# Score shift carried in channel 0, and value turns moved from VectorE to the transfer queue

## The diff under test

The normalized input of a token sums to zero over its channels, so the first column of each weight can be subtracted from all its columns; channel 0 of the weights is then zero and channel 0 of the input free. It holds 1.0 (`xf`), and the negated row maximum is put into row 0 of the projected `qkh` by eight transfers of 2 KB per iteration, in two halves. The matmul with the selector is dropped. The transposes of `pvT` and `v` become 16 and 32 transfers of 32 KB between SBUF tensors, issued from the sync queue in the order of the steps; `v` and the mask are double, so the copy `masko` goes. The first values step moves from after two score steps to after four; some other steps move too.

```diff
-BETWEEN = {0: ["v", "blocks", "keep"], 1: ["xT", "aT"], 2: ["low", "gate", "pv0"], 3: [("qk", 0), "omix1"],
+BETWEEN = {0: ["mT1", "blocks"], 1: ["xT", "aT"], 2: ["low", "gate", "pv0"], 3: [("qk", 0)],
...
-AFTER = {2: [("top", 0), "omix0", "pv1", ("top", 1)], 3: [("top", 2), ("qk", 1)],
-         4: [("shift", 0), ("top", 3), "mix", "res", ("qk", 3)],
-         5: [("shift", 2), "pvT", ("qk", 5)], 6: [("shift", 4)],
-         7: [("shift", 6), "vmix1", "stats"], 8: ["vmix2", "mT", "vmix3", "denT", "normalize", "weights"]}
+AFTER = {2: [("top", 0), "pv1", ("top", 1)], 3: [("top", 2), "omix0", ("qk", 1)],
+         4: [("shift", 0), ("top", 3), "mix", "omix1", ("qk", 3)],
+         5: [("shift", 2), "pvT", "res", ("qk", 5)], 6: ["mT0", ("shift", 4)],
+         7: [("shift", 6), "vmix1", "vmix2", "stats"], 8: ["vmix3", "denT", "normalize", "weights"]}
+VALUES_AT = {3: 0, 4: 1, 6: 2, 8: 3}
...
# the sync queue, in the order of FFN_ORDER
+                        if attend is not None and what == "weights":
...
+                        elif front is not None and what == "pvT":
+                            n = front + phase * B
+                            all_moved(sp, jobs, ("pv0", "pv1"), i)
+                            if n:
+                                sp.wait_ge(vmix_done, n)
+                            for n_e in range(NT * E):
+                                sp.dma_start(pvT[2 * n_e::32, :, :], pv[:, n_e // E, n_e % E, :]).then_inc(pvT_in, 16)
+                        elif front is not None and what in ("vmix0", "vmix1", "vmix2", "vmix3"):
+                            j, n = int(what[4]), front + phase * B
+                            moved(sp, jobs, what, i)
+                            for l in range(8 * j, 8 * j + 8):
+                                sp.dma_start(v_of[n % 2][l::32, :, :], vm[:, l, :]).then_inc(v_in, 16)
+                        elif (what == "mT0" and front is not None) or (what == "mT1" and attend is not None):
+                            half = int(what[2])
+                            moved(sp, jobs, what, i)
+                            for k in range(4):
+                                sp.dma_start(qkh[0:1, 4 * half + k, :, :].bitcast(F32), nmT[k:k + 1, half, :, :].bitcast(F32)).then_inc(nm_in[half], 16)
...
# VectorE
+            def less_first_column(at, n, ready):
+
+                first = first_column[:, at:at + n]
+                step.link(dve.tensor_copy(first, wst[:, at:at + n, 0]))
+                dve.tensor_tensor(wst[:, at:at + n, :], wst[:, at:at + n, :], first.unsqueeze(2).to_broadcast([P, n, C]),
+                                  ALU.subtract).then_inc(ready, 1)
...
-                        dve.transpose(pvT[:, :, :].rearrange("p l d -> p d l"),
-                                      pv[:, :, :, :, :].rearrange("p n e x d -> p d (n e x)")).then_inc(pvT_ready, 1)
...
-                            dve.transpose(v[:, :, :].rearrange("p g d -> p d g"),
-                                          vm[:, :, :].rearrange("p l d -> p d l")).then_inc(v_ready, 1)
...
# TensorE, the score step
+                        pe.wait_ge(nm_in[c // 4], 4 * 16 * (attend + (phase * B + 1)))
...
-                            pe.matmul(o[:, :], keyl[:, tj], qh, start=False, stop=False)
-                            done(pe.matmul(o[:, :], sel[:, c, :], nmT[:, :, :].rearrange("p a i -> p (a i)"), start=False, stop=True),
-                                 f"ST{c}{t}")
+                            done(pe.matmul(o[:, :], keyl[:, tj], qh, start=False, stop=True), f"ST{c}{t}")
...
# TensorE, the first values step
-                                    pe.wait_ge(v_ready, attend + (phase * B + 1))
+                                    pe.wait_ge(v_in, 16 * NL * (attend + (phase * B + 1)))
```

More of the change, by code:

```diff
@@ L34 @@
 NEG_BIG = -3.0e38
-CONSTS, POOL_STEPS, MASKS = 16, 15, 1
+CONSTS, MASKS = 16, 1
 EPS = 1e-5
@@ L54 @@
 NG, GH = 4, 4
-BETWEEN = {0: ["v", "blocks", "keep"], 1: ["xT", "aT"], 2: ["low", "gate", "pv0"], 3: [("qk", 0), "omix1"],
+BETWEEN = {0: ["mT1", "blocks"], 1: ["xT", "aT"], 2: ["low", "gate", "pv0"], 3: [("qk", 0)],
            4: [("qk", 2)], 5: [("shift", 1), ("qk", 4)], 6: [("shift", 3), ("qk", 6)], 7: [("shift", 5), ("qk", 7), "vmix0"], 8: [("shift", 7)]}
-AFTER = {2: [("top", 0), "omix0", "pv1", ("top", 1)], 3: [("top", 2), ("qk", 1)],
-         4: [("shift", 0), ("top", 3), "mix", "res", ("qk", 3)],
-         5: [("shift", 2), "pvT", ("qk", 5)], 6: [("shift", 4)],
-         7: [("shift", 6), "vmix1", "stats"], 8: ["vmix2", "mT", "vmix3", "denT", "normalize", "weights"]}
-STAGE_OF = {"denT": "attend", "weights": "attend", "blocks": "output", "aT": "output", "res": "output", "keep": "attend", "hold": "attend", "v": "attend", "stats": "norm", "normalize": "norm"}
+AFTER = {2: [("top", 0), "pv1", ("top", 1)], 3: [("top", 2), "omix0", ("qk", 1)],
[3 more added lines that the diff above has]
+VALUES_AT = {3: 0, 4: 1, 6: 2, 8: 3}
+STAGE_OF = {"denT": "attend", "weights": "attend", "blocks": "output", "aT": "output", "res": "output", "mT1": "attend", "hold": "attend", "stats": "norm", "normalize": "norm"}
 STAGE_OF.update({f"omix{j}": "output" for j in range(2)})
@@ L67 @@
     FFN_ORDER += [(STAGE_OF.get(what, "front"), what) for what in BETWEEN.get(k, ())]
-    if k and k % 2 == 0:
-        FFN_ORDER.append(("attend", ("values", k // 2 - 1)))
+    if k in VALUES_AT:
+        FFN_ORDER.append(("attend", ("values", VALUES_AT[k])))
     FFN_ORDER += [(STAGE_OF.get(what, "front"), what) for what in AFTER.get(k, ())]
@@ L73 @@
     name, c = what if isinstance(what, tuple) else (what, None)
-    if what == "mT":
-        FFN_BANKS[what] = [("mT", 2)]
-    elif what in ("xT", "gate", "pv0", "pv1", "res", "denT") or name == "qk" or name[1:4] == "mix":
+    if what in ("mT0", "mT1", "xT", "gate", "pv0", "pv1", "res", "denT") or name == "qk" or name[1:4] == "mix":
         FFN_BANKS[what] = [(f"qk{c}" if name == "qk" else what, side)]
@@ L187, in bank, with begin @@
         return self.at[name][0]
+    def begin(self, b, i):
+        return i * self.per[b] + self.base[b]
     def before(self, name, i):
@@ L212, in build @@
         self_f = sb("self_f", [P, H, P])
-        sel = sb("sel", [P, NPAIR, P], F32R)
         Gh = sb("Gh", [P, H, P], F32R)
@@ L233, in build @@
         xn = sb("xn", [P, NT, C])
+        xf = sb("xf", [P, NT, C])
+        first_column = sb("first_column", [P, 22])
         xT = sb("xT", [P, L])
@@ L245, in build @@
         grank = sb("grank", [P, 64])
-        mask = sb("mask", [P, NT, 2, H, E])
-        masko = sb("masko", [P, NT, H, E])
+        mask_of = [sb(f"mask{k}", [P, NT, 2, H, E]) for k in range(2)]
         mix = sb("mix", [P, H, NT, E, 2])
         mixT = sb("mixT", [P, H, NL])
-        pv = sb("pv", [P, NT, E, 2, DH])
+        pv = sb("pv", [P, NT, E, DH])
         pvT = sb("pvT", [P, NL, DH])
         vm = sb("vm", [P, NL, DH])
-        v = sb("v", [P, NT * H, DH])
+        v_of = [sb(f"v{k}", [P, NT * H, DH]) for k in range(2)]
         ones = sb("ones", [P, NG, 32])
         negm = sb("negm", [P, NT, H])
-        nmT = sb("nmT", [P, 2, L], F32R)
+        nmT = sb("nmT", [NPAIR // 2, 2, 2, L], F32R)
         PT = sb("PT", [P, 8, NT, L])
@@ L365, in build @@
         bdv_ready = sem("bdv_ready")
-        pvT_ready = sem("pvT_ready")
+        pvT_in = sem("pvT_in")
+        vmix_done = sem("vmix_done")
         qkhi_ready = sem("qkhi_ready")
-        v_ready = sem("v_ready")
+        v_in = sem("v_in")
         maskT_ready = sem("maskT_ready")
@@ L375, in build @@
         dw_in = sem("dw_in")
-        sel_ready = sem("sel_ready")
+        Wgv_ready = sem("Wgv_ready")
+        Wqk_ready = sem("Wqk_ready")
+        nm_in = [sem(f"nm_in{half}") for half in range(2)]
         conv_ready = sem("conv_ready")
@@ L519, in turn_of @@
                 def turn_of(jobs, i, norm, front, attend, output, part=None):
[L520 to L526, removed]
+                    for stage, what in FFN_ORDER:
+                        if part is not None and what not in part:
+                            continue
+                        if attend is not None and what == "weights":
+                            n = attend + phase * B
+                            sp.wait_ge(maskT_ready, n + 1)
+                            if n:
+                                sp.wait_ge(bdo_ready, 4 * n)
+                            for j in range(GH):
+                                sp.dma_start(maskP[32 * j:32 * j + 32, :, :], maskT[j::GH, :, :]).then_inc(maskP_in, 16)
+                        elif front is not None and what == "pvT":
+                            n = front + phase * B
+                            all_moved(sp, jobs, ("pv0", "pv1"), i)
+                            if n:
+                                sp.wait_ge(vmix_done, n)
[11 more added lines that the diff above has]
```

(94 more changed lines are left out.)

## The computation

```python
def ffn(x):                                     # H=16 heads, DH=64, E=8 experts, K=2
    q = einsum('btc,hdc->bhtd', x, Wq); k = einsum('btc,hdc->bhtd', x, Wk)
    w, sel = top_k(einsum('btc,hec->bthe', x, Ws), K)
    mix_v = einsum('bthk,bthke->bthe', sigmoid(w), one_hot(sel, E))
    proj_v = einsum('btc,edc->bted', x, Wv)
    v = einsum('bthe,bted->bhtd', mix_v, proj_v)
    probs = softmax(einsum('bhid,bhjd->bhij', q * DH**-0.5, k))
    attn = einsum('bhij,bhjd->bihd', probs, v)
    mask_o = one_hot(top_k(einsum('btc,hec->bthe', x, Wd), K)[1], E).sum(3)
    return einsum('bthe,bthd,efd->bthf', mask_o, attn, Wo).sum(2)

x = x + 0.5 * ffn(layernorm(x))
x = x + deltanet(layernorm(x))
x = x + 0.5 * ffn(layernorm(x))
```

## Baseline

| What | Value |
|---|---|
| Median of 3 runs | 1182.54 us (1172.31 to 1196.09) |
| Profiled execution | 1178.2 us, span 1176.5 us |
| TensorE busy | 1067.3 us, 91% |
| VectorE busy | 809.2 us, 69% |
| ScalarE busy | 538.0 us, 46% |
| GpSimd busy | 257.9 us, 22% |
| Chain that ended last | PE 63%, DVE 25%, issue 5%, POOL 3%, ACT 2%, DMA 1% |

### One profiled run, no edit

The page is one execution under the profiler, slowest core; times in us unless marked ns, Lnnn a source line. Parts: engine busy times, 40 slices in busy tenths (PEclk is TensorE's granted clock), DMA queues, the critical chain, the costliest instruction groups (busy, mean ns, idle before and its releaser), DMA issues.

```text
span 1176.5 us, 32012 instructions
## 1 busy us (share of the span) xinstructions
PE 1067.3 (91%) x13914; PEld 818.3 (70%) x13914; DVE 809.2 (69%) x1474; ACT 538.0 (46%) x1088; POOL 257.9 (22%) x273
## 2 busy tenths in 40 slices
PE   6789999999999995789999987799999999999995
PEld 4667777777777763677777766667777777777763
DVE  4868878788887743564666656568888777887831
ACT  2255554645556452332333333154555646455452
POOL 6302222223212222110111112002321222232211
PEclk9799999999999997895999998699999999999998
DMA  4000000000000000000000000000000000000001
GB/s 104 1 1 6 2 6 1 6 4 4 6 1 6 2 6 6 2 3 2 3 3 3 3 3 2 1 1 4 4 6 1 6 2 6 6 1 6 2 6 41
DMA packets 12457, 8.23 MB, mean 7 GB/s; under 512 B 2976, under 2 KB 12320, under 8 KB 12320
## 3 DMA queue, kind: packets, MB, share of 16 engines
q1 hardware_dynamic: 11504, 5.79, 1.8%
q10 hardware_dynamic: 816, 0.39, 0.1%
HBM read 3.04 MB, written 1.05 MB: 3 GB/s over the span
## 4 chain that ended last, share of the span: by engine, by line
PE 63%; DVE 25%; issue 5%; POOL 3%; ACT 2%; DMA 1%; SPq 0%; DVEq 0%; POOLq 0%; ACTq 0%
PE bank L1223 7%; PE bank L1370 7%; DVE negm L886 6%; PE bank L1258 6%; DVE pvT L874 6%; PE bank L1199 4%; PE bank L1207 4%; PE bank L1210 4%; PE bank L1209 4%; PE bank L1208 4%; DVE qkl L880 3%; PE bank L1228 3%; PE bank L1183 3%; PE bank L1190 2%; POOL vm L627 2%
## 5 line engine op out<-in xcount | busy, mean ns | idle before, releaser
L1004 ACT ACTIVATE PT<-bank 128x512 f32<-128x512 f32 x256 | 153.0, 599 | 104.7 <-PE bank L1210 103.1
L886 DVE TENSOR_REDUCE negm<-bank 128x2 f32<-128x512 f32 x256 | 164.9, 688 | 45.9 <-PE bank L1199 45.8
L652 POOL TENSOR_TENSOR bdv<-mixT,own_half 128x512 f32<-128x512 f32 x64 | 84.5, 1353 | 272.9 <-DVE mixT L870 272.9
L1017 ACT ACTIVATE qkh<-bank 128x512 fp32r<-128x512 f32 x128 | 76.6, 598 | 138.6 <-PE bank L1192 135.1
L659 POOL TENSOR_TENSOR bdo<-maskP,own 128x512 f32<-128x512 f32 x64 | 88.7, 1418 | 192.8 <-DMA maskP<-maskT 192.8
L880 DVE TENSOR_TENSOR qkl<-bank,qkh 128x512 fp32r<-128x512 f32 x128 | 87.9, 687 | 60.0 <-ACT qkh L1017 59.5
L1223 PE MATMUL bank<-PT,v 128*32 128x256 f32 x2048 | 123.8, 382 | 2.5 <-ACT PT L1004 1.6
L1199 PE MATMUL bank<-xTh,qkh 128*128 128x256 f32 x512 | 101.0, 311 | 22.0 <-DVE negm L886 20.9
L1010 ACT ACTIVATE attn<-bank 128x256 f32<-128x256 f32 x128 | 69.2, 645 | 96.5 <-PE bank L1223 90.3
L1199 PEld LDWEIGHTS bank<-xTh,qkh 128*128 128x128 f32 x512 | 77.4, 197 | 50.0 <-issue 36.9
L1207 PE MATMUL bank<-qkh,keyh 128*128 128x512 f32 x256 | 111.1, 434 | 0.0
(11 more groups left out here) (218 smaller groups left out, 1980.4 us busy)
## 6 DMA issues: line engine op xcount, KB each, us to landing
maskP<-maskT SPq DMA_DIRECT2D x64, 32.0 KB, 1.8
x<-L_attn_hidden_states SPq DMA_DIRECT2D x1, 896.0 KB, 8.9
out<-x SPq DMA_DIRECT2D x1, 896.0 KB, 4.8
bdv<-L_ffn_Wq SPq DMA_DIRECT2D x1, 512.0 KB, 4.9
bdv<-L_ffn_Wk SPq DMA_DIRECT2D x1, 512.0 KB, 6.7
bdv<-L_ffn_Wv ACTq DMA_DIRECT2D x1, 256.0 KB, 5.3
bdv<-L_ffn_Wo SPq DMA_DIRECT2D x1, 256.0 KB, 7.2
x<-L_attn_hidden_states SPq DMA_DIRECT2D x1, 128.0 KB, 2.7
```

The source lines that it names most:

```text
L886: dve.tensor_reduce(negm[:, :, h], bank[b][:, :].rearrange("p (n j) -> p n j", n=NT), X, ALU.max, negate=True).then_inc(free[b], 1)
L1004: act.activation(PT[:, slot:slot + 2, t, :], read(f"ST{c}{t}")[:, :].rearrange("p (a i) -> p a i", a=2), ACT.Exp, scale=DH ** -0.5).then_i ...
```

## Measured

Slower: a run takes 9.2% more time than it did.

The changed kernel takes 1287.6 us (median; 1285.4 to 1291.5) against 1183.3 us for the kernel before: the ratio is 1.092, 95% interval 1.084 to 1.100. It is slower by 9%, where the prediction had 1130 us and at most 1215 us. The profiled execution has a span of 1285.6 us against 1176.5 us.

A forecast was written before the change was run, and what follows sets the result against it. TensorE was taken to set the pace, busy 49.5 of 50.7 us per iteration, with VectorE's long transposes also in the chain. Half of 75 to 80 us kept, plus some 10 us at phase edges, gave 1130 us, range 1080 to 1215 us.

The forecast's parts named there:

- the tight place: Mixed values, from first mixing step to first values: 32 transfers take 16 to 21.5 us against 19 to 20 us of work.
- the high case: Mixed-value stream at 0.6 us a transfer: 19 us for 32, 21.5 us with landing and eviction, a wait of about 2 us.
- 0.6 us, for the eviction: Mixed-value stream: the eviction adds about 0.6 us to the time of the 32 transfers.
- 1.8 us had been added: Mixed-value stream: landing adds 1.8 us to the time of the 32 transfers.
- two more score steps: Between first mixing step and first values: two more, shorter score steps stretch 16.8 us to 19 to 20 us.
- The low price of 0.43 us an issue: Mixed-value stream priced by the small loads: 14 us for 32 transfers, 16 us in all, hidden.
- The strongest way to slower: Value transfers at 0.75 us or more: stream 26 us, TensorE waits 7 us and 2 us, kernel near 1240 us.
- one of 2 us at the output mix: In the slower case, TensorE waits 2 us at the output mix; mask transfers queue behind the value stream.
- 3.8 us per iteration on the dropped matmul: Feed-forward phases: the fourth matmul of each of 16 score tiles, 0.24 us each in the chain, is removed.
- 2 us on VectorE's waits: Feed-forward phases: VectorE loses two 4.4 us transposes and a copy, so its estimated 2 us of chain waits largely go.
- 75 to 80 us in all: Gain of dropped matmuls and VectorE's waits over some 14 full iterations; half is taken as kept.
- the 10 us that the prediction took for the edges of the phases: At the phases' edges: some 10 us of gain, added to the kept half of 75 to 80 us.

## Looking back

### Why the prediction was wrong

**The cause.** The change turns the mixed values by 32 transfers in a row through one queue, and the first values step must wait for the last of them. The stream takes 24.4 us from the first issue to the last landing, and TensorE has only 16.5 us of other work meanwhile (220.7 to 237.2 us). So TensorE stands still for about 8 us in each of 16 attention turns, 131 us in all, and it starts again at a granted clock of 0.50 (its 1.2 GHz), which makes the first values step 1.4 us longer in the iteration shown; over the kernel the matmuls of the values steps are busy 25 us longer. With the mixed values alone turned back to VectorE the kernel takes 1136.9 us instead of 1287.6 us; with half of the transfers left out it takes 1139.9 us. Wait and slower matmuls come to 156 us, near these differences of about 150 us, and no other part of the change has a cost near this.

**The step that failed: the stream and the work that hides it.** The prediction named this stretch as the tight place, put the stream at 16 to 21.5 us and the work that hides it at 19 to 20 us, both counted from the first mixing step, and so a wait of 0 to 2 us. The mechanism was right, and four terms of its sum were off. Counted the same way, the last transfer landed after 26.2 us and TensorE came to the values step after 18.3 us, which leaves 7.9 us. Against the high case the difference is made up of these:

- The stream began 1.8 us after the mixing step did. The prediction put 0.6 us, for the eviction, and left out the matmuls of the step, 1.1 us.
- The 32 issues took 20.5 us, not 19. The price per issue was nearly right, 0.64 us where four transfers in 2.38 us had given 0.6 us.
- The last transfer landed 3.9 us after the queue was through with its issue (4.5 us after the issue began), where 1.8 us had been added. This is the largest miss on the stream. The 1.8 us came from the mask, whose transfers go in groups of four and write 32 partitions in pieces of 1 KB; a value transfer writes four partitions in pieces of 256 bytes. In the landing times of the trace the first one of the row is in 2.5 us after its issue began, the last one 4.5 us after.
- The work that hides the stream was 0.7 to 1.7 us shorter than estimated. The prediction counted two more score steps before the first values (and the description of the change says from after two to after four). The order of the steps adds only one: counted from 0, the first values came with score step 2 and now come with step 3, so after four score steps instead of three. A score step is six matmuls of 0.23 to 0.24 us in the chain after, 1.4 us; with one more the work would have been about 19.7 us, as estimated.

The low price of 0.43 us an issue came from loads and should have had no weight: the shortest issue of a value transfer took 0.53 us, and the stream has to be priced by transfers issued in a row.

**The strongest way to slower came true, at another price.** The prediction gave 1240 us for a stream of 26 us, with a wait of 7 us at the first values and one of 2 us at the output mix. The stream and the first wait came close to this (24.4 and 7.9 us), the second did not show: the blocks for the output mix were ready, and their matmuls followed the values step without a gap. The time came out 48 us above it, though. The prediction does not add its 1240 us up; it fits 9 us of waits less the full 5.8 us of gains in each of 16 turns (1234 us). The gains measured were smaller, as follows, and the prediction has no term for the slower clock after a wait.

**The gain was sized too high.** The prediction put 3.8 us per iteration on the dropped matmul and 2 us on VectorE's waits, 75 to 80 us in all (14 times 5.8 us is 81 us), and kept half of it. With the shift in channel 0 alone, both turns left on VectorE, an iteration fell by 0.8 us to 49.9 us and the kernel by 1%: TensorE had less to do and waited for VectorE instead, 60 us in the three longest waits against 31 us before. Moving the projections to transfers brought it to 48.2 us and 1136.9 us. With no stream in the way (half of it left out) it was 47.2 us, 3.5 us below the kernel before and not 5.8 us. The two terms were added as if TensorE's and VectorE's work lay in the chain one after the other; the longer waits for VectorE show that they took up part of TensorE's saving. How much of this is the new order of the steps was not measured alone, nor were the 10 us that the prediction took for the edges of the phases. The subtraction of the first columns had no term: at the start of the kernel the first matmul with the folded weights (`Gh`) begins at 30.04 us, 5.0 us later than before (25.04 us).

**What is not explained.** The delta-rule block between the phases, which the change doesn't touch, took 226.4 us against 216.9 us (over the same stretch of its matmuls), with a granted clock of 0.91 against 0.94. In the experiments it took 218.5 to 235.0 us with clocks of 0.95 to 0.86, and the kernel with half of the transfers left out, faster as a whole than the one before, still took 228.7 us there at 0.88. So some 10 of the 109 us of span go with the clock there, and why it differs between kernels stays open. It stays open too why the queue's pace fell from 0.58 to 0.70 us an issue within a row of 32; with the transfers shared by two queues all 32 were issued in 15.2 us.

**The packets of one transfer.** With the projections by transfer there are 33,792 packets more in the queue than without, for 256 transfers: 132 each, 128 pieces of 256 bytes and four more. The Trainium skill ("DMA: Bandwidth & Descriptors", section "Why a DMA increments its semaphore by 16 and not by 1") says that a transfer runs on the largest number of engines up to 16 that divides the slowest dimension of both sides, and that each engine closes with a write of its own to the semaphore. With four partitions at the destination that would be four engines, and the four extra packets agree. The same page ("Issuing engines are not separate DMA queues") says that issuing from several engines saves only the time to start a transfer, which it calls usually small beside the transfer itself. For a single transfer the trace agrees (the last one: issue 0.7 us, landing 4.5 us after its start); for the row it does not carry over, since the issues filled 20.5 of the 24.4 us.

### What to carry to other kernels

When a transpose of a compute engine is replaced by many transfers, price the whole row of them: issue time in a row times their number, plus the landing of the last one behind a full queue, against the work that the consumer really has until it needs the last one, counted step by step in the new order. Here 16 such transfers with slack paid 26 us, and 32 with too little slack cost about 147 us. Leave a good margin, because a wait on TensorE cost more than its length here: after 7.9 us of it the granted clock was 0.50, and the next 32 matmuls took 3.3 us instead of 1.9 us. And when two engines both stand in the chain, a cut on one of them can be worth only what the other leaves free: 0.8 us of 3.8 us here.

### What was not expected of the hardware

- The landing of 32 KB was 1.8 us for a mask transfer (32 partitions, groups of four). For the value transfers (four partitions) the landing times of the trace have 2.5 us for the first and 4.5 us for the last in a row of 32. With half of them left out it was 4.6 us at the end of a row of 16 too; behind 16 transfers of the projections, of the same shape, it was 2.8 us. So the number of transfers in the row alone does not set it.
- An issue took 0.58 us on average in the first 16 of a row of 32 (9.3 us), as in rows of 16 (9.3 and 9.4 us), and 0.70 us in the last 16 (11.2 us).
- An idle TensorE of 7.9 us was followed by a stretch at a granted clock of 0.50: the same 32 matmuls took 3.3 us in the chain and 1.9 us a few microseconds later.
- ScalarE did nothing else while it issued transfers from its own queue: eight issues held it for 5.5 us.
